# Weighing the values of the first attention in bursts of four context chunks instead of one

### Which function is being tuned?

```python
q = (xq @ Wq.T + bq).reshape(B, N, 16, 8).transpose(0, 2, 1, 3)
k = (xk @ Wk.T + bk).reshape(B, M, 16, 8).transpose(0, 2, 1, 3)
v = (xv @ Wv.T + bv).reshape(B, M, 16, 8).transpose(0, 2, 1, 3)
scores = jnp.einsum('bhnd,bhmd->bhnm', q, k) * 8 ** -0.5
weights = jax.nn.softmax(scores, axis=-1)
out = jnp.einsum('bhnm,bhmd->bhnd', weights, v)
return out.transpose(0, 2, 1, 3).reshape(B, N, 128) @ Wo.T
...
x = x + L0_xattn(layernorm(x), ctx, ctx)   # B=16, N=56, M=1500
x = x + L0_ffn(layernorm(x))               # quantised, width 384
x = x + L1_xattn(layernorm(x), ctx)        # three iterations with a GRU
x = x + L1_ffn(layernorm(x))               # eight experts, width 512
```

### Which lines change?

`weigh` now takes four chunks at a time, in the steps 5, 9 and 1 (of the next batch): first the four chunks' matmuls for the first three heads of every group, then those for the fourth head. The ring of `probs` goes from three buffers to six, for which the scratch memory of dynamic DMAs is cut to 1024 bytes. The units of the maxima are spread anew over the steps, keys and values are made a step earlier, the first `k_low` and the evacuation of the output move by a step, and `pv_done` counts bursts.

```diff
--- before.py
+++ after.py
@@ -21,6 +21,9 @@
 CTX = 1500
 CH = 125
 NCH = CTX // CH
+AT_ONCE = 4
+WEIGHS = NCH // AT_ONCE
+RING_P = 6
 PAD = 4
 HEADS, HD = 16, 8
 GROUPS = 4
@@ -130,7 +133,7 @@
         q_rep = sbuf("q_rep", [3 * GR, GROUPS, T], F16, stack=sa)
         q_hi = sbuf("q_hi", [128, T], F16, stack=sa)
         v_aug = [sbuf(f"v_aug{p}", [128, NCH, GROUPS, VAUG], stack=sa) for p in range(2)]
-        probs = [sbuf(f"probs{p}", [128, COLS], stack=sa) for p in range(3)]
+        probs = [sbuf(f"probs{p}", [128, COLS], stack=sa) for p in range(RING_P)]
         out_raw = sbuf("out_raw", [128, BATCH, GW], stack=sa)
         tile_max = sbuf("tile_max", [128, MAXT, NK], stack=sa)
 
@@ -280,13 +283,13 @@
         UNITS = MAXT * NK
         FIRST_STEPS = [2, 2, 2, 2, 2, 2, 2, 2, 2, 2, 1, 0]
         FIRST_VALUES = {7: 0, 9: 1, 11: 2}
-        PER_STEP = [2, 2, 2, 2, 2, 2, 2, 2, 1, 1, 1, 2]
+        PER_STEP = [2, 1, 2, 2, 2, 1, 2, 2, 2, 1, 2, 2]
         AHEAD = 10
         UNITS_AHEAD = sum(PER_STEP[AHEAD:])
         assert sum(PER_STEP) == UNITS == sum(FIRST_STEPS) and len(PER_STEP) == NCH
 
-        KEYS_AT = {9: (2, 0), 11: (2, 1), 1: (1, 2)}
-        VALUES_AT = {3: 0, 5: 1, 7: 2}
+        KEYS_AT = {8: (2, 0), 10: (2, 1), 0: (1, 2)}
+        VALUES_AT = {2: 0, 4: 1, 6: 2}
         FOLDS = 7
 
         STACK_DMAS = 3 * GROUPS
@@ -598,8 +601,8 @@
 
             def exp(b, c):
                 act.wait_ge(scores_ready, NCH * b + c + 1)
-                wait(act, pv_done, NCH * b + c - 2)
-                nc.scalar.activation(probs[c % 3][0:CH, :].rearrange("p (k w) -> p k w", k=2),
+                wait(act, pv_done, WEIGHS * b + (c - 2) // AT_ONCE)
+                nc.scalar.activation(probs[c % RING_P][0:CH, :].rearrange("p (k w) -> p k w", k=2),
                                      score_tile(c)[0:CH], ACT.Exp,
                                      scale=float(HD) ** -0.5 / W_SCALE).then_inc(exp_done, 1)
 
@@ -613,7 +616,7 @@
 
             def v_evacuate(b, p, f):
                 act.wait_ge(v_ready, NV * b + f + 1)
-                wait(act, pv_done, NCH * (b - 1))
+                wait(act, pv_done, WEIGHS * (b - 1))
                 src = ps[0:CH, MISC, :].rearrange("p (n r) -> p n r", r=GR)
                 dst = v_aug[p][0:CH, VCH * f:VCH * (f + 1)].rearrange("p c g r -> p (c g) r")
                 nc.scalar.activation(dst[:, :, HD + 1:], src[:, :, 0:GR - HD], ACT.Copy, scale=1.0 / W_SCALE)
@@ -826,7 +829,7 @@
                 nc.vector.tensor_copy(qstack[p][3 * GR:STACK_ROWS, :], shift_psum[p][3 * GR:STACK_ROWS, 0:COLS]).then_inc(shift_done, 1)
 
             def evacuate_output(b):
-                wait(dve, pv_done, NCH * (b + 1))
+                wait(dve, pv_done, WEIGHS * (b + 1))
                 nc.vector.tensor_copy(out_raw[:, b, :], ps[:, OUTB, 0:GW]).then_inc(out_done, 1)
 
             nc.vector.memset(eps_ln[:], LN_EPS).then_inc(ready, 1)
@@ -890,11 +893,11 @@
                     later = 1 if c < AHEAD else 2
                     if c == AHEAD and batches:
                         shift_rows(b + 1, 1 - p)
-                        if batches == 2:
-                            k_low(*others(b, p, 2), 0)
+                    if c == AHEAD - 1 and batches == 2:
+                        k_low(*others(b, p, 2), 0)
                     if later <= batches:
                         maxima(*others(b, p, later), step_units(PER_STEP, c))
-                    if c == 0 and not (isinstance(b, int) and b == 0):
+                    if c == 1 and not (isinstance(b, int) and b == 0):
                         evacuate_output(b - 1)
                     if c == AHEAD - 1 and batches:
                         shift_halves(b + 1, 1 - p)
@@ -1238,16 +1241,18 @@
                 if c == 0:
                     wait(pe, out_done, b)
                     pe.wait_ge(v_done, NV * (b + 1))
-                pe.wait_ge(exp_done, NCH * b + c + 1)
+                pe.wait_ge(exp_done, NCH * b + c + AT_ONCE)
                 three = (GH - 1) * TOK
-                for g in range(GROUPS):
-                    nc.tensor.matmul(ps[GR * g:GR * g + (GH - 1) * HD + 1, OUTB, 0:three], v_aug[p][0:CH, c, g, HD:],
-                                     probs[c % 3][0:CH, GW * g:GW * g + three], start=(c == 0), stop=(c == NCH - 1),
-                                     skip_group_check=True)
-                for g in range(GROUPS):
-                    last = nc.tensor.matmul(ps[GR * g:GR * g + HD + 1, OUTB, three:GW], v_aug[p][0:CH, c, g, 0:HD + 1],
-                                            probs[c % 3][0:CH, GW * g + three:GW * (g + 1)], start=False,
-                                            stop=(c == NCH - 1), skip_group_check=True)
+                for of in range(c, c + AT_ONCE):
+                    for g in range(GROUPS):
+                        nc.tensor.matmul(ps[GR * g:GR * g + (GH - 1) * HD + 1, OUTB, 0:three], v_aug[p][0:CH, of, g, HD:],
+                                         probs[of % RING_P][0:CH, GW * g:GW * g + three], start=(of == 0), stop=(of == NCH - 1),
+                                         skip_group_check=True)
+                for of in range(c, c + AT_ONCE):
+                    for g in range(GROUPS):
+                        last = nc.tensor.matmul(ps[GR * g:GR * g + HD + 1, OUTB, three:GW], v_aug[p][0:CH, of, g, 0:HD + 1],
+                                                probs[of % RING_P][0:CH, GW * g + three:GW * (g + 1)], start=False,
+                                                stop=(of == NCH - 1), skip_group_check=True)
                 last.then_inc(pv_done, 1)
 
             def first_keys():
@@ -1306,10 +1311,10 @@
                         keys(b + KEYS_AT[c][0], KEYS_AT[c][1])
                     if c in VALUES_AT and batches:
                         values(b + 1, VALUES_AT[c])
-                    if c:
-                        weigh(b, p, c - 1)
-                    elif not (isinstance(b, int) and b == 0):
-                        weigh(b - 1, 1 - p, NCH - 1)
+                    if c in (5, 9):
+                        weigh(b, p, c - 5)
+                    elif c == 1 and not (isinstance(b, int) and b == 0):
+                        weigh(b - 1, 1 - p, NCH - AT_ONCE)
                     maxima(*others(b, p, later), second)
                     if also:
                         also(c)
@@ -1339,7 +1344,7 @@
                     pick_rows(0, 1 - (c - 3) // GH, (c - 3) % GH)
 
             main(15, 1, 0, first_picks)
-            weigh(15, 1, NCH - 1)
+            weigh(15, 1, NCH - AT_ONCE)
             pe.wait_ge(out_done, BATCH)
             for k in (1, 0):
                 for s in range(GH):
@@ -1572,7 +1577,7 @@
     from concourse.bass_utils import run_bass_kernel_spmd
 
     laid = layouts({name: np.asarray(a) for name, a in inputs.items()})
-    nc = bacc.Bacc("TRN2", target_bir_lowering=False, num_devices=1)
+    nc = bacc.Bacc("TRN2", target_bir_lowering=False, num_devices=1, dynamic_dma_scratch_size=1024)
     dram = {name: nc.dram_tensor("in_" + name, a.shape, mybir.dt.from_np(a.dtype), kind="ExternalInput").ap()
             for name, a in laid.items()}
     out = nc.dram_tensor("out_x", (D, T), F32, kind="ExternalOutput").ap()
```

### What did one profiled run look like?

The page is one execution under the profiler, slowest core; times in us unless marked ns, Lnnn a source line. Parts: engine busy times, 40 slices in busy tenths (PEclk is TensorE's granted clock), DMA queues, the critical chain, the costliest instruction groups (busy, mean ns, idle before and its releaser), DMA issues.

```text
span 880.8 us, 24033 instructions
## 1 busy us (share of the span) xinstructions
PE 739.6 (84%) x8992; PEld 496.6 (56%) x8992; DVE 582.9 (66%) x1064; ACT 547.0 (62%) x1166; POOL 425.9 (48%) x496
## 2 busy tenths in 40 slices
PE   5778999999999999998570557888788876799997
PEld 2254666666666666665230337877788765344443
DVE  4975777777777777761458556767866774656563
ACT  3354666666666666664036349888987893355554
POOL 1859566666666666600004003444554431266664
PEclk9798999999999999999775877989988998799999
DMA  6315344444444444230210320542444241121200
GB/s 194 90 54 176 89 125 124 122 122 122 122 122 122 122 122 122 52 77 2 103 68 0 123 95 2 197 169 73 147 146 147 75 162 57 36 72 36 72 1 22
DMA packets 26288, 85.60 MB, mean 97 GB/s; under 512 B 5524, under 2 KB 7060, under 8 KB 26212
## 3 DMA queue, kind: packets, MB, share of 16 engines
q1 hardware_dynamic: 26216, 84.63, 30.2%
HBM read 65.72 MB, written 0.46 MB: 75 GB/s over the span
## 4 chain that ended last, share of the span: by engine, by line
PE 53%; DVE 15%; POOL 11%; issue 9%; ACT 8%; DMA 2%; SPq 1%; POOLq 0%; DVEq 0%; ACTq 0%
PE ps L1214 8%; POOL ctx_lo L579 8%; PE ps L1244 7%; PE ps L1231 7%; PE ps L1432 5%; ACT c_prob L723 4%; PE ps L1201 4%; PE ps L1190 4%; PE ps L1418 3%; DVE tile_max L809 2%; PE ps L1324 2%; PE ps L1248 2%; ACT w0T L723 2%; PE ps L1178 2%; PE ps L1169 1%
## 5 line engine op out<-in xcount | busy, mean ns | idle before, releaser
L809 DVE TENSOR_REDUCE tile_max<-ps 128x1 f32<-128x500 f32 x336 | 214.8, 675 | 74.7 <-PE ps L1214 73.9
L602 ACT ACTIVATE probs<-ps 125x896 f32<-125x896 f32 x192 | 176.1, 917 | 106.4 <-PE ps L1231 106.1
L1214 PE MATMUL ps<-k_hi,qdiag 128*128 128x500 f16 x336 | 130.9, 392 | 12.3 <-DVE tile_max L809 11.0
L723 ACT ACTIVATE c_prob<-ps,c_bias,row_scale 125x56 f32<-125x56 f32 x384 | 116.0, 490 | 0.7 <-DVE c_bias L1042 0.4
L1231 PE MATMUL ps<-qstack,kstack 98*125 98x224 f16 x768 | 108.4, 263 | 0.4 <-issue 0.2
L579 POOL TENSOR_TENSOR ctx_lo<-ctx_hi,ctx_lo 128x448 f16<-128x448 f32 x64 | 72.2, 1128 | 70.7 <-ACT ctx_lo L768 70.7
L1231 PEld LDWEIGHTS ps<-qstack,kstack 98*125 98x125 f16 x768 | 86.8, 138 | 19.9 <-issue 5.6
L1244 PE MATMUL ps<-probs,v_aug 125*25 125x168 f32 x1536 | 94.2, 317 | 0.5 <-ACT probs L602 0.5
L556 POOL TENSOR_TENSOR c_prob<-c_prob,c_weight 125x672 f32<-125x672 f32 x32 | 42.0, 1312 | 104.5 <-DVE c_weight L1056 104.5
L484 POOL TENSOR_TENSOR qstack<-q_rep,slot_mask 96x224 f16<-96x224 f32 (+1 forms) x64 | 34.2, 563 | 85.5 <-PE ps L1231 83.2
L1486 PE MATMUL ps<-ctx_lo 128*128 128x448 f16 x192 | 68.5, 357 | 6.7 <-DVE ctx_hi L1152 3.0
(11 more groups left out here) (224 smaller groups left out, 1755.9 us busy)
## 6 DMA issues: line engine op xcount, KB each, us to landing
row_tiles<-in_ctx_rows_wide SPq DMA_DIRECT2D x40, 774.0 KB, 5.7
ctx<-in_ctxT SPq DMA_DIRECT2D x16, 750.0 KB, 5.4
rows_in<-in_ctx_rows SPq DMA_DIRECT2D x16, 750.0 KB
kstack<-k_hi SPq DMA_DIRECT2D x128, 93.8 KB, 2.7
kstack<-k_lo SPq DMA_DIRECT2D x64, 93.8 KB, 2.7
ctx_hi<-in_wg SPq DMA_DIRECT2D x8, 256.0 KB, 2.6
ctx_hi<-in_wu SPq DMA_DIRECT2D x8, 256.0 KB, 3.0
ctx_hi<-in_wd SPq DMA_DIRECT2D x8, 256.0 KB, 3.7
```

What stands on the lines that cost most here:

```text
L602: nc.scalar.activation(probs[c % 3][0:CH, :].rearrange("p (k w) -> p k w", k=2), score_tile(c)[0:CH], ACT.Exp, scale=float(HD) ** -0.5 / W ...
L723: last = nc.scalar.activation(c_prob[n % PROBS][:, c, :], ps[0:CH, 2 * (n % 2) + c // 6, bass.ts(c % 6, TOK)], ACT.Exp, bias=c_bias[n % 2] ...
L809: nc.vector.reduce_max(tile_max[:, u % MAXT, u // MAXT:u // MAXT + 1], ps[:, MAXB + (u + p) % 2, 0:KCOLS], AX.X).then_inc(max_done, 1)
L1214: nc.tensor.matmul(ps[:, MAXB + (u + p) % 2, 0:KCOLS], qdiag[p][:, bass.ts(t, 128)], k_hi[p][:, bass.ts(j, KCOLS)], start=True, stop=True) ...
```

### How long did it take before?

| what | value |
|---|---|
| measured, median of 3 runs | 880.88 us (875.12 to 883.88) |
| the profiled execution's own time | 883.04 us |
| its span in the profile | 880.8 us |
| stretch of 200 to 250 us: TensorE busy, granted clock | 49.15 us of 50, 1.00 |
| the same stretch: VectorE, ScalarE, GpSimd busy | 37.07, 33.65, 36.03 us |
| granted clock, mean of the span | 0.918 |

### What was predicted before the run?

TensorE was taken as the bound; per batch 22.35 - 1.3 - 0.6 + 1.9 = 22.35 us, no change, give or take half a microsecond. A lean to a small gain gave 877 us, range 862 to 892.

### Faster or slower?

Faster: a run takes 1.6% less time than it did.

The changed kernel takes 865.61 us, the kernel before 879.42 us (medians of four runs each). The ratio is 0.984, with a 95% interval of 0.980 to 0.988. The profiled execution of the changed kernel took 868.57 us, with a span of 866.5 us.

The account below looks back on a forecast made before the run.

Parts of the forecast that it names:

- TensorE sets the pace: Where the change acts, TensorE bounds the kernel: busy 49.15 of 50 us at full clock, a batch taking 22.35 us.
- The passages: Entering and leaving a weighing on TensorE: about 0.15 us each; nine of twelve go, saving 1.3 us a batch.
- The waits for VectorE: New waits of TensorE: 0.35 us each in steps 3 and 7, 1.2 us in steps 11 and 0; 1.9 a batch.
- The waits that went with the old order: TensorE's waits for VectorE's maxima before the change, 8.4 us in 13 batches: 0.6 us a batch, taken as saved.
- The last batch: At the end of the attention, the late weighing of the final batch costs about 1 us.
- The time: Whole kernel: likeliest 877 us, range 862 to 892; chance of over 1% faster 0.35, within 1% 0.41, slower 0.24.

### Why the prediction held, and where it was off

**The main cause.** Weighing four chunks together makes the same multiplications cheaper for TensorE, which sets the pace: four chunks cost 1.76 us in one burst and 4 x 0.61 = 2.44 us one by one. That is 2.04 us a batch. About 0.8 us of it is given back in waits for VectorE (1.56 us a batch, before 0.79), and a batch goes from 22.29 to 21.24 us on average; over 13 batches this is 13.7 of the 14.3 us by which the profiled span shrank. The gain is not the burst's alone: bursts with the old tables of steps took 890.78 us, the new tables without bursts 897.44 us, both slower than the kernel before (878 to 882 us), and together they take 865.61 us.

**TensorE sets the pace: right.** With VectorE's maxima halved in the kernel before (one run), TensorE was busy 49.93 of 50 us, and the batch fell only from 22.29 to 21.50 us.

**The passages: right mechanism, size off.** A passage is the entering and leaving of a weighing. The prediction put 0.15 us on one, and 1.3 us a batch on the nine that go. They are worth 0.68 / 3 = 0.23 us each and 2.04 us a batch. This is the term that was mis-sized most. The fourth head's part was put at 0.16 us, with only the rest counted as passage, but interleaving the heads in a burst showed that part at 0.09 us when weighing goes on and at 0.21 us before the scores. So 0.12 us that looked like its own work is the way out. The matmuls of a weighing use four column groups side by side, the others the whole array; the weight loads of the changed kernel show what this does:

```profile
208.67 0.10 PEld L1217 LDWEIGHTS ps<-k_hi,qdiag 128*128 128x128 f16 x1
209.07 1.00 PEld L1248 LDWEIGHTS ps<-probs,v_aug 125*25 125x25 f32 x32 [0.30 <-issue]
210.09 0.55 PEld L1253 LDWEIGHTS ps<-probs,v_aug 125*9 125x9 f32 x32
210.73 0.38 PEld L1234 LDWEIGHTS ps<-qstack,kstack 98*125 98x125 f16 x4
```

The load for the maximum at 208.76 us starts ahead of its matmul. The first load of the burst starts only with its matmul at 209.07, and the scores' load only at 210.73: nothing is loaded ahead across either border. The Trainium skill, page "TensorEngine Tiling (Array Packing)", section "Key Properties", says that a change of tiling mode, unlike a change of tile, drains TensorE. The trace agrees in so far as the change costs time, about 0.2 us for a way in and out (0.09 + 0.12 us), and going between the parts of 25 and 9 columns costs none: with the heads interleaved the kernel took 863.86 us, against 865.61 us.

**The waits for VectorE: right in place, a little large.** Expected were 1.9 us a batch in the new steps: 0.35 us in each of two light steps (without a burst or a projection), which measured 0.33 us, and 1.2 us where the shift's rows and the lower key halves crowd, which measured 0.36 + 0.54 = 0.90 us. The waits that went with the old order were put at 0.6 us; the kernel before with its maxima halved gives 0.79 us. With the measured terms the sum is -2.04 + 1.56 - 0.79 = -1.27 us a batch. The batch in which the 1.56 us were counted took 21.12 us, against 22.35 us for one before: -1.23 us, so the terms account for it. The average over 13 periods is -1.05 us, less in part because the first two after the change still carry the start (22.0 and 21.7 us).

**The last batch: wrong.** A loss of about 1 us was expected for its late weighing. From the last transposes of the shift to the first projection the attention took 28.2 us instead of 32.3, a gain of 4.1 us. The last burst does wait 1.0 us for the last exponential, but nothing waits for the burst: it ends at 401.1 us, and VectorE, busy with the first half of the outputs, copies its result only at 402.0 us. From the start of that work on VectorE to TensorE's last 16 matmuls lie 4.46 us in both kernels (411.68 to 416.14, and 397.98 to 402.44 us). Two parts changed. The stretch up to there is 2.6 us shorter (17.6 us instead of 20.2), for which the passages of three bursts account for 2.0 us. The last 16 matmuls are 1.5 us shorter, and this is the clock:

```profile
416.14 7.80 PE L1324 MATMUL ps<-out_raw,kstack 128*128 128x448 f32 x16 [2.52 <-DVE out_raw L830]
416.00:418.00 2.00, 1.86 (x3) 1.05 (x4) 0.08 (x1) 0.00 (x0) 0.00 (x0) 0.50 0.00 0
```

in the kernel before, and after:

```profile
402.44 6.28 PE L1329 MATMUL ps<-out_raw,kstack 128*128 128x448 f32 x16 [1.37 <-DVE out_raw L833]
402.00:404.00 2.00, 1.56 (x4) 0.87 (x5) 0.39 (x2) 0.00 (x0) 0.00 (x0) 1.00 0.00 0
```

The second row of each is a stretch of 2 us, with the granted clock third from its end. Before, TensorE had one short weighing and then idled 2.52 us, and it began these matmuls at a clock of 0.50; after, it had a whole burst and idled 1.37 us, and the clock stayed at 1.00. The same holds in the profiles of the other kernels: 0.50 in those that weigh single chunks, 1.00 in those with bursts. So 1.5 of the 14.3 us were luck as far as the prediction goes.

**The start: not foreseen.** The first lower key half now stands ahead of the last maximum and the shift in VectorE's order. In the first batch it waits for transfers of the key stack:

```profile
78.38 0.74 DVE L803 SCALAR_TENSOR_TENSOR k_lo<-ps,bk_scaled,k_hi 128x500 f16<-128x500 f32 x1 [7.62 <-DMA kstack<-k_hi]
...
80.38 0.91 PE L1224 MATMUL ps<-ident,neg_pair 128*2 128x128 f16 x7 [7.55 <-DVE neg_pair L824]
```

With this half made late again the second batch's shift was over 5.4 us earlier, but every batch then took 22.39 us and the kernel 879.12 us, since TensorE waited 1.26 us for it in step 10. The move pays, at a price once.

**The time.** Foreseen were 877 us, in a range of 862 to 892 us; measured are 865.61 us, a gain of 1.6% near the lower end. A gain of over 1% had a chance of 0.35, less than a change within 1% with 0.41. The sum of the prediction came to no change, and 877 us was a lean below it. Of the 1.27 us a batch that the sum lacked, 0.74 us are in the passages, 0.34 us in the new waits and 0.19 us in the old ones, all three in the same direction. The start lost 2.6 us that were not foreseen, and the end gained 4.1 us where 1 us of loss was expected. What six buffers or the smaller scratch memory do alone was not tried; the kernel with bursts in the old steps had both and took 890.78 us.

### What carries over to other kernels?

Where small matmuls in column groups alternate with full ones, count the passages, and take the price of one from a place where the same kind follows itself: a part's distance to the next instruction of another kind holds the way out. Gathering work into bursts on the engine that sets the pace must come with a new order for the rest, since every partner now gets its work unevenly; test the two together as well as each alone, as here each alone lost 0.8 to 1.0 us a batch and both won 1.05. And when a step is moved ahead in an engine's order, look at what it waits for and what stands behind it: one lower key half, a step earlier, saved 1.15 us a batch and cost 5.4 us once.

### What was not expected of the hardware?

- Going from the column-grouped matmuls to full ones costs about 0.12 us, and no more when the ones behind are in float32: the 32 matmuls of the fourth heads are 0.50 us from the scores in half precision (210.23 to 210.73 us) and 0.51 us from a full float32 matmul in the last batch of the changed kernel:

```profile
388.81 0.58 PE L1253 MATMUL ps<-probs,v_aug 125*9 125x56 f32 x32
389.32 1.02 PE L1329 MATMUL ps<-out_raw,kstack 128*128 128x448 f32 x2
```

- The key stack's transfers are a limit close behind: with the maxima halved in the changed kernel, VectorE waited for them 25.9 us in 13 batches, 9.2 us once and 1.4 us on average in the others, though the DMA engines were busy only 0.39 to 0.49 of the time between 100 and 300 us. The time goes into issuing them: a batch has twelve, SyncE takes 0.59 us to issue each, one after the other, and the chain that ended last between 150 and 200 us is issuing for 31.7% and the transfers themselves for 9.1%.
- A stretch of TensorE can start slow because of what came before it: 16 full float32 matmuls took 7.6 us, up to the start of the next work, after 2.52 us of idling, with a granted clock of 0.50 at first, and 6.1 us after 1.37 us of idling, at 1.00.
